# The product of heads and inverses three units earlier, and half of a batch's V between two groups of scores

## The diff under test

`normalise` stands behind the maxima of unit 7 instead of those of unit 10 (the last step that has one keeps its own place). The first four tiles of V of batch 1 are made by TensorE between the two groups of scores ahead of the first step, in one bank that ScalarE empties after the exponentials of unit 0; in units 8 and 10 of the first step V is left out in return.

```diff
-INVERSE_AT, NORMAL_AT = (CT, 2), (10, 5)
+INVERSE_AT, NORMAL_AT = (CT, 2), (7, 5)
...
-    def __init__(self, u, last):
+    def __init__(self, trip, u):
+        last = trip == DTS - 1
         after = STEPS - 1 - u if last else STEPS
...
-        self.v = after >= 2
+        self.v = after >= 2 and (trip or u)
...
-            vs.add(2)
+            vs.add(3)
...
-            for pair in range(2):
-                pe.wait_ge(s_z, NT - 2 + 2 * pair)
-                score_part(0, 0, 0, pair)
+            pe.wait_ge(s_z, NT - 2)
+            score_part(0, 0, 0, 0)
+            for t in range(CT):
+                v_part(0, 1, 0, t, CT)
+            pe.wait_ge(s_z, NT)
+            score_part(0, 0, 0, 1)
...
                     used.add()
+                    if trip == u == n == 0:
+                        v_out(0, 1, 0, CT)
```

More of the change, by code:

```diff
@@ L578, in step @@
             def step(trip, u, last):
-                plan = Plan(u, last)
+                plan = Plan(trip, u)
                 p = part_before(trip, u)
@@ L1608, in step @@
                     weights_split(trip, wvs, wv)
-                if Plan(u, last).qk:
+                if Plan(trip, u).qk:
                     split(trip, 2)
```

## The computation

```python
xn = _layernorm(x)                                  # x: 2 x 1024 x 512
q, k, v = jnp.split(xn @ w_attn + b_attn, 3, -1)    # 32 heads of 16
scores = einsum('bqhd,bkhd->bhqk', q, k) * SCALE + alibi, causal
out = einsum('bhqk,bkhd->bqhd', softmax(scores), v)
s = out @ w_proj + b_proj
g = silu(xn @ kernel + bias + delta_of_loras(xn))
x = x + s * g
```

## Where the time went without the edit

| what | value |
|---|---|
| time, median of three runs | 723.52 us (722.78 to 723.9) |
| the profiled execution's own time, its span | 723.09 us, 721.1 us |
| busy TensorE, VectorE, ScalarE, GpSimd | 649.0, 523.4, 437.6, 177.5 us |
| the product `normalise` (L1482), nine of them | 751 to 1277 ns, median 1275 |
| matmuls of V (L758) | 768, 48.2 us busy (63 ns each) |
| Q and K in unit 0 (L743, twelve matmuls) on the chain, first step | 2.65 us |
| the same in the other steps on the chain | 1.42 us |

### Its profile

One profiled execution on the slowest core, in us unless ns is written; L12 is line 12 of the kernel. 1 busy time (PEld: TensorE's weight loads), 2 busy tenths in 40 slices (PEclk: granted clock), 3 DMA queues, 4 the chain that ended last, 5 costly groups with the idle time before them and its releaser, 6 DMA issues.

```text
span 721.1 us, 17606 instructions
## 1 busy us (share of the span) xinstructions
PE 649.0 (90%) x7385; PEld 325.9 (45%) x7385; DVE 523.4 (73%) x895; ACT 437.6 (61%) x583; POOL 177.5 (25%) x148
## 2 busy tenths in 40 slices
PE   2479889998999999999999999999999988889994
PEld 1257623333454544545454455445454443424341
DVE  6887055672877878787777878787887878765546
ACT  4673201114878777786878678687867766655620
POOL 3576000000352104023211401330240027026000
PEclk9599989999999999999999999999999999999998
DMA  8921421121020220112021111202141122036024
GB/s 317 281 90 46 115 62 60 71 93 59 10 85 15 67 70 32 48 56 80 10 71 59 38 50 43 88 17 73 52 160 36 40 78 75 10 100 242 10 96 178
DMA packets 48710, 57.43 MB, mean 80 GB/s; under 512 B 19632, under 2 KB 26040, under 8 KB 48376
## 3 DMA queue, kind: packets, MB, share of 16 engines
q1 hardware_dynamic: 46328, 52.12, 22.9%
q10 hardware_dynamic: 2304, 4.20, 1.5%
HBM read 29.09 MB, written 9.11 MB: 53 GB/s over the span
## 4 chain that ended last, share of the span: by engine, by line
PE 73%; DVE 15%; DMA 4%; issue 2%; POOL 2%; ACT 2%; SPq 1%; ACTq 0%; DVEq 0%
PE accp L842 17%; PE fillp L743 12%; PE fillp L781 10%; PE stp L818 9%; DVE tops L1361 9%; PE fillp L758 6%; PE stp L901 6%; PE fillp L942 3%; PE stp L826 2%; PE fillp L792 2%; PE stp L904 2%; POOL qks L1540 1%; DMA sc<-inv_d 1%; DMA sc<-raw 1%; DVE sc L1482 1%
## 5 line engine op out<-in xcount | busy, mean ns | idle before, releaser
L1361 DVE TENSOR_REDUCE tops<-fillp 128x4 f32<-128x512 f32 x576 | 371.5, 686 | 135.1 <-PE fillp L781 96.9
L1165 ACT ACTIVATE probs<-stp,exp_scale 128x1024 f32<-128x1024 f32 (+3 forms) x384 | 330.8, 896 | 86.7 <-PE stp L826 67.7
L842 PE MATMUL accp<-probs,va 128*32 128x512 f32 (+3 forms) x1536 | 165.4, 503 | 3.4 <-DVE raw L1397 2.4
L781 PE MATMUL fillp<-qks 51*128 51x512 f16 (+3 forms) x832 | 120.4, 316 | 16.8 <-DVE tops L1361 16.4
L818 PE MATMUL stp<-qks 53*128 53x512 f16 (+3 forms) x768 | 128.9, 331 | 4.7 <-ACT probs L1165 4.4
L743 PE MATMUL fillp<-xs,wqks 128*128 128x256 f16 (+1 forms) x696 | 96.4, 289 | 5.3 <-POOL wqks L1548 5.3
L818 PEld LDWEIGHTS stp<-qks 53*128 53x128 f16 x768 | 37.8, 93 | 99.9 <-issue 56.6
L781 PEld LDWEIGHTS fillp<-qks 51*128 51x128 f16 x832 | 42.6, 93 | 83.2 <-DVE tops L1361 71.8
L743 PEld LDWEIGHTS fillp<-xs,wqks 128*128 128x128 f16 x696 | 64.4, 99 | 30.3 <-issue 11.7
L1529 POOL CAST pieces<-qk 128x512 f16<-128x512 f32 x32 | 19.5, 610 | 189.0 <-ACT qk L1069 189.0
L826 PE MATMUL stp<-maskb,identb 64*128 64x64 bf16 (+1 forms) x1024 | 64.3, 202 | 0.0
(11 more groups left out here) (147 smaller groups left out, 526.3 us busy)
## 6 DMA issues: line engine op xcount, KB each, us to landing
qks<-pieces SPq DMA_DIRECT2D x192, 64.0 KB
g_d<-probs ACTq DMA_DIRECT2D x16, 256.0 KB, 2.0
att<-raw SPq DMA_DIRECT2D x32, 128.0 KB
sc<-inv_d SPq DMA_DIRECT2D x7, 512.0 KB
probs<-in_L_attn_hidden_states SPq DMA_DIRECT2D x2, 1024.0 KB, 11.3
att<-w_qk SPq DMA_DIRECT2D x1, 2048.0 KB, 11.9
wqk<-w_qk SPq DMA_DIRECT2D x8, 256.0 KB, 2.7
xs<-g_d SPq DMA_DIRECT2D x2, 1024.0 KB, 8.6
```

The costliest lines, as they stand in the source:

```text
L781: m = pe.matmul(to[half][:, at:at + w], q_of(u, half, ROWS_MAX, pair, t * P, (t + 1) * P), k_of(u, half, ROWS_MAX, pair, first * P, first ...
L842: m = pe.matmul(accp[VC * h:VC * (h + 1), CH - w:CH], va[b][:, kb, g * HG + h, :], probs[(exps.n // 2 - 1) % 3][:, h, 0:w], start=(kb == 0 ...
L1165: act.activation(buf[:, 2 * pair:2 * pair + 2, 0:w], stp[i % 2][:, :, 0:w], ACT.Exp, scale=exp_scale[:, 0:1]).then_inc(s_exp, 1)
L1361: dve.tensor_reduce(tops[:, at:at + CT], bank[:, :].rearrange("p (s n) -> p s n", n=P), AX.X, ALU.max)\
```

## Forecast, written ahead of the run

In the attention steps TensorE and VectorE were taken to alternate as the limit. Gains of 6.1 (product), 0.8 (clock) and 2.0 us (V left out) sum to 8.9 us, giving 714.6 us, range 712.2 to 718.2 us.

## Measured

New time over old: 0.9884, so faster.

The changed kernel takes 713.94 us (713.64 to 717.49, four runs); the ratio to the kernel before is 0.9884, interval 0.9863 to 0.9904, so about 1.2% faster (the kernel before took 723.71 us, 722.78 to 723.92, over four runs). The span of its profiled execution is 711.8 us, 9.3 us shorter than before.

A forecast was written before the change was run, and what follows sets the result against it.

The forecast's parts named there:

- the term of 6.1 us: Six attention steps carrying the product: moved from unit 10 to behind unit 7's maxima, it saves 1.01 us in each.
- the inverses land 1.8 us ahead of the product: Behind unit 7: transfer issued at 256.67 us, taking 4.62 us, lands near 261.3 us, 1.8 us before the product.
- V in the gap: Ahead of the first step: V's 3.0 us fill TensorE's 3.04 us wait; full clock for twelve matmuls gives 0.8 us.
- the V left out of units 8 and 10: First step: 3.0 us of V go, but VectorE's maxima become the limit there, so 2.0 us are counted.
- The way to a slower end: Inverses some 3.5 us later stall VectorE ahead of unit 8, 1.8 us in six steps; 728 us; slower 0.03.

## Review

### Why the prediction came out, and which of its terms did not

The change makes the kernel faster, 713.94 against 723.71 us, mainly because the product of heads and inverses now stands where VectorE waits for TensorE, instead of where TensorE waits for VectorE. The work consists of 16 steps of twelve units each, most of them 31.5 us long and written below as (trip, step). The product's move alone brought the kernel to 716.93 us (722.82 us beside it), and in its trace the steps that carry the product and lie between (0,2) and (2,3) fell from 32.55 to 31.5 or 31.6 us, the length of a step without it.

- The prediction said that the product costs 1.01 us in each of six steps behind unit 10 and nothing behind unit 7, since its 1.28 us fit into an idle 1.65 us. Right for five steps: ten steps around them became 5.01 us shorter. With a product of 16 columns instead of 1024 at the old place a step also took 31.53 us. With the whole product at the end of unit 9, where 0.77 us were idle, 0.34 us of it showed, although GpSimd began its work on it 1.0 us earlier than with the 16 columns: it was VectorE's time that counted and not GpSimd's.
- The sixth of these steps, (3,0), gave 2.47 us up to V in the next, so the term of 6.1 us is 7.5 us in the traces. The extra 1.46 us is TensorE's clock, which fell to 0.50 there in the profile before and stayed at 1.00 after. It is no fixed part of the product's price: with V moved alone, and the product in its old place, the clock held too.
- It said that the inverses land 1.8 us ahead of the product. There was hardly a margin. In five of the six steps the product did not wait; in the sixth it started 577.01 - 570.42 = 6.59 us after the issue of its transfer began, having waited 0.19 us for it, within the idle time. The prediction took 4.62 us from a transfer at the end of the kernel as the same one, but that moves 256 KB and those of the six steps 512 KB. That this came out is due to the idle 0.45 us left behind the product, of which the sixth step kept 0.18 us, and not to the 1.8 us.
- It said that V in the gap costs little and may keep the clock, worth 0 to 1.2 us, taken as 0.8 us. The first half held: the first matmul of Q and K starts as long after the first scores as before (4.47 us, now 4.48 us). The second was mis-sized: with V in the gap and made again later, so that only the gap differs, the first step fell by 1.61 us, more than the top of that span. In all four profiles without V in the gap the twelve matmuls behind it took 2.24 to 2.65 us on the chain, in all four with V there 1.42 us. The lower clock had slowed what follows them as well: before, it was still 0.90 on the mean from 178.5 to 182.0 us.
- It said that the V left out of units 8 and 10 gives 2.0 us, with VectorE as the new limit. This is the step that failed. It gave 1.30 us in the first step: of the 2.9 us of V left out TensorE spent 1.01 us waiting for ScalarE's exponentials in unit 8, which the prediction did not name, and 0.58 us waiting for VectorE's maxima in unit 10. And 0.87 us went back in the second step, where ScalarE waited 1.86 us for fourteen transfers that the sync queue takes 8.9 us to issue, a wait that the prediction left out; 0.43 us remain. When the first six transfers were issued earlier, that wait went and the second step was back at 31.53 us. The Trainium skill, page "DMA: Bandwidth & Descriptors", section "Issuing engines are not separate DMA queues", says that the time to initiate a transfer is usually small relative to the transfer. Here most issues took 0.59 us each and the last transfer landed 1.68 us after its issue, so one issue is the smaller part; but the fourteen stand in a row in one queue, and their 8.9 us set the wait.

The sum came close by luck in part, because the errors offset each other: 1.4 us too little for the product, 0.8 us too little for the gap, 1.6 us too much for the V left out. By the traces the terms give 7.48 + 1.61 + 0.43 = 9.5 us; the first step started 0.38 us later, as TensorE's first scores ahead of V already did (0.37 us), and the rest after (3,1) took 0.16 us less, which makes the span's 9.3 us. The way to a slower end, inverses that come 3.5 us later, did not show. Its price was also too high: by the prediction's own times they would land at 264.8 us and the product end at 266.1 us, 1.3 us behind the 264.73 us at which the next maxima started, not 1.8 us.

What stays open: the product's and V's moves alone were 5.9 and 5.1 us faster by their medians, together more than the 9.8 us of both. The clock's fall in the sixth step, absent from both of their profiles, may be counted twice; the runs without a profile do not show it.

### What to carry to other kernels

Ask of each operation on an engine that alternates as the limit which engine waits for which at that very place: 1.28 us of VectorE cost 1.0 us behind unit 10, 0.34 us behind unit 9 and nothing behind unit 7. Work that fills a gap of the matrix engine may pay by the clock it holds rather than by the time it takes away elsewhere: the filled gap gave 1.61 us, and V made twice was no slower than V made once (712.88 against 713.94 us). Before a stretch is shortened, look for a queue whose issue time is fixed and whose last transfer is awaited just behind it.

### What the runs showed that was not expected

TensorE's granted clock falls in some profiles and not in others at the same work, and each fall costs about 1.5 us: 1.46 us between steps (3,0) and (3,1), and 1.55 us in the first step when six of the sync queue's fourteen transfers were issued earlier. With the product behind unit 10 it fell between (3,0) and (3,1) in two profiles of three (one of them with the 16 columns), and with it behind unit 7 or 9 in none of five, which is too few to say that the place decides. Such falls are one likely source of the spread of up to 5 us between runs of one kernel; that was not tried by itself.
